# First layer of a four-layer model: attention sums spread over the block, first products of the next block at its end, and GpSimd multiplying in the routing weights of experts 9 to 15

## The chip, the core and the metric

The kernel runs on one core of one Trainium2 chip. A time is the device time of the whole program, from start to end, in microseconds. Time before: 2492.77 us, the median of 3 runs (2489.09 to 2494.6).

## What is computed

Four layers run one after the other over x, 8 sequences of 512 tokens with 128 features. Each is `x + s * silu(f)`, where s is an attention and f a feed-forward part of the same normed tokens. Only the first layer (code name layer 0) is changed:

```
xn = layernorm(x)
q, k, v = split(xn @ w_attn.T); 16 heads of 8 features
phi(a) = elu(a) + 1 = max(a, 0) + min(exp(a), 1)
y[t] = phi(q[t]) . sum_{u<=t}(phi(k[u]) v[u]) / (phi(q[t]) . sum_{u<=t} phi(k[u]) + 1e-6)
s = y @ w_proj.T
scores = sigmoid(xn @ gate_w.T); the 8 best of 16 by scores + expert_bias
combine = their scores, normed to sum 1, x 2.826, zero for the others
f = sum_e combine[e] * down_e(silu(gate_e xn) * up_e xn)  +  down_s(silu(gate_s xn) * up_s xn)
x = x + s * silu(f)
```

All 16 experts are computed for all tokens; the shared expert is number 0 of 17.

## The kernel before, in words

A block is one sequence: 512 tokens as four chunks (i = 0 to 3) of 128. `linear_moe_layer` is a hardware loop over 8 blocks (`Fori(0, B)`) on each of four engines, with an order of work written out by hand; engines meet only through semaphores that count per block. A second linear layer (layer 2) shares the helpers `linear_*` and `prep_*`, the other two layers do not.

For each chunk: TensorE's q/k/v product (line 1379, float32, 384 columns) fills one PSUM bank; ScalarE takes `e_qk` = exp (line 1286) and `v_one` = v with a row of ones (line 1287); GpSimd takes the minimum with 1 (line 1297); VectorE makes `phi` (line 1317) and `u` = phi(k) times v for 9 x 128 columns (line 1332). GpSimd splits u into `u_hi` (line 1306) and the rest `u_lo` (line 1341). TensorE's sums (line 1396) multiply both with a triangle of ones into banks 0 to 2, 6 products for chunk 0 and 12 for each later one, since the chunk before is completed. VectorE multiplies them with phi(q) to `w` (line 1354), reduces to `num` (line 1358), and divides: `den`, `den_inv`, `o` (lines 1362 to 1369). `o` is transposed (line 1408) into bank 3 and multiplied by wo (line 1795) to `s_t`.

For each expert k: TensorE computes gate(k) into bank 5 and up(k) into bank 6, each as three products of 512 columns (lines 163 to 165, `product3`, split float32r weights and tokens `xnT_hi`, `xnT_lo`). ScalarE takes `silu` (line 1536), VectorE `hid_raw` = silu x up (line 1662, here "raw"). A product with `select` (line 1753) spreads the routing weight of expert k over all partitions in bank 7, ScalarE copies it to `c_all` (line 1547), and VectorE multiplies it in: `hid` (line 1671, here "scaled"). `down(k)` (line 1729, float32) adds into bank 4. Expert 0 has no routing weight; its raw is hid. Two buffers each of silu, c_all, hid_raw and hid.

The router: eight small products (line 1766), `lg_exp` on ScalarE, then about 20 small instructions on VectorE (lines 1611 to 1641) to `c_tok`, four transposes (line 1745), the copy `c_t` on ScalarE (line 1566) and its remainder on VectorE (line 1647, "weights_lower"), which select products need.

End of a block: ScalarE's silu of bank 4 is `gate` (line 1584), GpSimd's `upd` = gate x s_t (line 1515), four transposes into bank 2 (line 1805), VectorE adds to x (line 1709). The exponential and the silu are in different function tables of ScalarE: one table load ahead of `e_qk(0)`, one ahead of the first silu of a block.

The order of work before: the end of a block holds only the q/k/v product of the next block's chunk 0. TensorE then has logits, q/k/v 1 and 2, expert 0, q/k/v 3, sums 0, expert 1, sums 1, experts 2 and 3, sums 2, experts 4 and 5, sums 3, experts 6 to 16. VectorE: phi and u of chunks 0 and 1, the whole router, phi 2 and 3, and so on. The q/k/v products use banks 3 and 4 in turn. GpSimd: minimum 0, minimum 1, u_hi 0, minima 2 and 3, u_lo 0, then u_hi and u_lo of the others, the norm's reciprocal root for the next block, upd.

## Time and profile before

| | before |
|---|---|
| median of 3 runs | 2492.77 us |
| profiled execution, its own time | 2487.62 us |
| its span | 2485.8 us |
| busy: TensorE / VectorE / ScalarE / GpSimd | 2039.2 / 1759.7 / 1071.3 / 1149.7 us |
| mean granted TensorE clock | 0.90 of full speed |

The profile is of one execution. Busy times are sums over the instructions of an engine; a product's end is modelled, and where products overlap in the pipeline the distance between two starts tells the rate, not the duration. In a timeline row the brackets at its end give the idle time of the engine before the instruction and what ended it. A granted clock of 1.00 is TensorE at 2.4 GHz, 0.50 is 1.2 GHz; a value between is the mean of a stretch that has both.

### The profile page before, as it was taken

The numbers are of one execution on the slowest core, as the hardware profiler recorded it, in microseconds if no ns is written. First come the engines' busy times: TensorE is split into PE (matmuls) and PEld (weight loads), VectorE is DVE, ScalarE is ACT, GpSimd is POOL, SyncE is SP. The second block draws the span as 40 slices with busy tenths as digits, with TensorE's granted clock in tenths as the row PEclk, the third lists the DMA queues.
The fourth block names the chain that finished last, engine by engine and source line by source line (L and its number), as shares of the span: only waits on it lengthen the run. The fifth ranks groups of instructions, "written<-read, shape, count | busy, mean of one in ns | idle before, by whom it ended". The sixth has DMA issues, their size and how long they took to land. (4 is left out here: it accounts for less than half of the span.)

```text
span 2485.8 us, 47371 instructions
## 1 busy us (share of the span) xinstructions
PE 2039.2 (82%) x12718; PEld 1522.7 (61%) x12719; DVE 1759.7 (71%) x4680; ACT 1071.3 (43%) x2211; POOL 1149.7 (46%) x1229
## 2 busy tenths in 40 slices
PE   2888888888679999999991777776699999998994
PEld 2555555565556666667991565655466666665994
DVE  5778777778687777674544867777788888886444
ACT  2433333433236555565552223232245555554663
POOL 2213332213346455453553434334277777775444
PEclk9998899988689999999995888876699999999997
DMA  7200000000110000001222000001000000000224
GB/s 249 87 0 0 0 0 0 0 0 0 47 42 14 10 10 13 10 10 46 75 68 86 0 0 0 0 0 56 37 11 11 10 10 10 10 10 25 72 69 128
DMA packets 43186, 76.09 MB, mean 31 GB/s; under 512 B 8966, under 2 KB 32646, under 8 KB 42118
## 3 DMA queue, kind: packets, MB, share of 16 engines
q1 hardware_dynamic: 29644, 52.97, 6.4%
q0 software_dynamic: 9216, 19.94, 2.4%
q10 hardware_dynamic: 4224, 2.10, 0.3%
q8 instruction: 30, 0.49, 0.1%
q14 instruction: 72, 0.59, 0.1%
HBM read 52.96 MB, written 35.00 MB: 35 GB/s over the span
## 5 line engine op out<-in xcount | busy, mean ns | idle before, releaser
L842 DVE CUSTOM_DVE_ANT_0 psum<-psum,causal_q 128x512 f32<-128x512 f32 (+3 forms) x1024 | 472.6, 521 | 94.8 <-PE psum L1059 79.2
L578 ACT ACTIVATE probs<-psum 128x384 f32<-128x384 f32 (+1 forms) x768 | 347.9, 527 | 196.6 <-PE psum L1083 194.8
L448 POOL TENSOR_SCALAR qm<-q,head_mask 16x512 fp32r<-16x512 f32 x256 | 176.8, 701 | 273.2 <-PE psum L1083 185.8
L1059 PE MATMUL psum<-k,qm 96*128 96x256 f32 (+2 forms) x1024 | 252.6, 351 | 58.5 <-DVE neg_max L842 36.1
L1059 PEld LDWEIGHTS psum<-k,qm 96*128 96x128 f32 x1024 | 171.3, 192 | 119.7 <-issue 31.9
L509 POOL DMA_INDIRECT y_rows<-probs,to_row x160 | 155.1, 969 | 192.0 <-ACT probs L647 165.7
L1083 PE MATMUL psum<-qm,k 128*128 128x256 f32 (+2 forms) x1024 | 227.8, 344 | 0.0
L439 POOL TENSOR_SCALAR qm<-q,head_mask 96x512 fp32r<-96x512 f32 x256 | 187.7, 736 | 73.7 <-DVE q L810 66.8
L1103 PE MATMUL psum<-probs,vs 128*32 128x128 f32 (+3 forms) x2048 | 194.6, 454 | 3.9 <-DVE probs L852 3.3
L1083 PEld LDWEIGHTS psum<-qm,k 128*128 128x128 f32 x1024 | 170.8, 190 | 12.3
L1536 ACT ACTIVATE silu<-psum 128x512 f32<-128x512 f32 x136 | 81.2, 597 | 224.7 <-PE psum L165 223.0
L1219 PE MATMUL psum<-wdn,probs 128*128 x1280 | 162.9, 275 | 0.0
L163 PE MATMUL psum<-xnT_hi,wup_hi 128*128 128x512 f32 x272 | 149.5, 550 | 12.4 <-DVE hid_raw L1662 12.4
L1729 PE MATMUL psum<-hid,wdn 128*128 128x512 f32 x272 | 147.2, 624 | 13.0 <-DVE hid L1671 13.0
L1219 PEld LDWEIGHTS psum<-wdn,probs 128*128 128x128 f32 x1280 | 153.2, 192 | 0.0
L463 POOL DMA_INDIRECT sorted<-tok,place x128 | 137.0, 1070 | 30.0 <-issue 27.7
L1662 DVE TENSOR_TENSOR hid_raw<-psum,silu 128x512 f32<-128x512 f32 x128 | 88.6, 692 | 84.4 <-PE psum L165 84.2
L1306 POOL TENSOR_SCALAR u_hi<-u 128x1152 fp32r<-128x1152 f32 x64 | 81.0, 1266 | 132.5 <-DVE u L1332 128.9
L842 DVE DVE_READ_ACCUMULATOR2_ANT neg_max<- 128x1 f32 x1024 | 141.9, 139 | 0.6
L457 POOL TENSOR_TENSOR probs<-probs,far 128x384 f32<-128x384 f32 x128 | 129.0, 1009 | 6.0
L1341 POOL TENSOR_TENSOR u_lo<-u,u_hi 128x1152 fp32r<-128x1152 f32 x48 | 127.1, 2647 | 3.3
L117 POOL TENSOR_SCALAR var_eps<-mean_var 128x4 f32<-128x4 f32 x18 | 3.5, 195 | 269.0 <-DVE mean_var L97 269.0
(266 smaller groups left out, 4979.6 us busy)
## 6 DMA issues: line engine op xcount, KB each, us to landing
xs<-sorted SPq DMA_DIRECT2D x84, 144.0 KB
probs<-y_rows SPq DMA_DIRECT2D x32, 256.0 KB, 4.0
wup<-l_wup SPq DMA_DIRECT2D x2, 2048.0 KB, 8.4
wdn<-l_wdn SPq DMA_DIRECT2D x2, 2048.0 KB, 8.5
y_rows<-probs,to_row POOLq DMA_INDIRECT x160, 2.2
stage<-l_wup SPq DMA_DIRECT2D x17, 128.0 KB, 2.5
x_res<-L_attn_x ACTq DMA_DIRECT2D x8, 256.0 KB, 7.0
sorted<-tok,place POOLq DMA_INDIRECT x128, 2.4
```

What stands on the lines that cost most here:

```text
L163: pe.matmul(out, w_hi, m["xnT_hi"][:, :], start=True, stop=False)
L439: pool.tensor_scalar(qm[0:96, h % QM, :], q4[0:96, gr, :].bitcast(F32), g["head_mask"][0:96, h:h + 1], 1.0, ALU.mult, ALU.mult).then_inc(s ...
L448: pool.tensor_scalar(qm[96:112, h % QM, :], q4[96:112, gr, :].bitcast(F32), g["head_mask"][96:112, h:h + 1], 1.0, ALU.mult, ALU.mult).then ...
L463: pool.indirect_dma_start(sorted_rows[:, :], bass.IndirectOffsetOnAxis(place[:, way, t:t + 1], 0), tok[:, t, :], None).then_inc(scattered, 16)
L509: pool.indirect_dma_start(y_rows[:, :], bass.IndirectOffsetOnAxis(to_row[:, u, h:h + 1], 0), y_sb[:, u, h, :], None).then_inc(y_out[u].sem ...
L578: act.activation(probs[:, h % RH, at:at + n], bank[c][:, lo:lo + n], ACT.Exp, scale=float(HD) ** -0.5).then_inc(s["probs"].sem, 1)
L842: dve.tensor_tensor_reduce(src[:, lo:lo + n], src[:, lo:lo + n], g["causal_q"][:, T - n:T], -1.0, 3e38, ALU.add, ALU.min, neg_max[:, h // ...
L1059: last = pe.matmul(out[:, lo:lo + n], qm[0:96, h % QM, i * P:(i + 1) * P], k4[0:96, gr, 0:n], start=lo == 0, stop=True, skip_group_check=True)
L1083: last = pe.matmul(bank[c][:, lo:lo + n], k4[:, gr, kb * P:(kb + 1) * P], qm[:, h % QM, T - n:T], start=False, stop=True, skip_group_check ...
L1103: last = pe.matmul(bank[6 + gr % 2][32 * j:32 * j + 32, q0:T], vs[:, gr % 2, kb, j, :], probs[:, (4 * gr + j) % RH, at:at + T - q0], start ...
L1219: last = pe.matmul(out, hid[u % 2][:, c, h * P:(h + 1) * P], wdn[:, bass.ds(e, 1), c * D:(c + 1) * D] .rearrange("p a c -> p (a c)"), star ...
L1729: pe.matmul(bank[4][:, :], wdn[:, k, :], hid[:, k % 2, :], start=k == 0, stop=k == NE - 1).then_inc(s["dn"].sem, 1)
```

## The change

- The loop runs 4 times over two bodies; `xnT_hi` and `xnT_lo` get two buffers, one for each body (only in the first layer; `m["xnT_hi"]` stays for the other). 
- The end of a block's TensorE order holds gate(0) and up(0) of the next block and three of its q/k/v products, in banks 3, 0 and 1; the fourth uses bank 4. raw(0) and silu(0) of the next block are at the end of VectorE's and ScalarE's order.
- Attention sums move to later places: after experts 4, 6, 9 and 12. The output transposes and wo move to experts 15 and 16, the norm of the next block to experts 8 to 12.
- The router is cut into `choose` and `combine`, before any `u`; GpSimd's minima all come first.
- raw and scaled are separate steps with four hid_raw buffers; scaled is on VectorE for experts 1 to 8 and 16, on GpSimd for 9 to 15.
- `linear_vector_out` is cut into sums and divide; ScalarE's silus run up to two experts ahead of the weight copies at the start.

```diff
+BY_VECTOR = (1, 2, 3, 4, 5, 6, 7, 8, 16)
+BY_GPSIMD = (9, 10, 11, 12, 13, 14, 15)
+        m["qkv_at"] = (3, 0, 1, 4)
...
+        def scaled(engine, b, k):
+            engine.wait_ge(s["hid_raw"].sem, s["hid_raw"].now(b, k + 1))
+            engine.wait_ge(s["c_all"].sem, s["c_all"].now(b, k))
+            if k >= 2:
+                engine.wait_ge(s["dn"].sem, s["dn"].now(b, k - 1))
+            else:
+                engine.wait_ge(s["dn"].sem, s["dn"].before(b, NE))
+            engine.tensor_tensor(hid[:, k % 2, :], hid_raw[:, k % 4, :], c_all[:, k % 2, :],
+                                 ALU.mult)\
+                .then_inc(s["hid_p" if k in BY_GPSIMD else "hid"].sem, 1)
...
         def _(pool):
                 linear_gpsimd_min(pool, s, m, b, 0)
                 linear_gpsimd_min(pool, s, m, b, 1)
-                linear_gpsimd_u(pool, s, m, b, 0)
                 linear_gpsimd_min(pool, s, m, b, 2)
                 linear_gpsimd_min(pool, s, m, b, 3)
-                linear_u_lo(pool, s, m, b, 0)
-                for i in range(1, NB):
+                for i in range(NB):
                     linear_gpsimd_u(pool, s, m, b, i)
                     linear_u_lo(pool, s, m, b, i)
                 prep_gpsimd(pool, s, m, b + 1)
+                for k in BY_GPSIMD:
+                    scaled(pool, b, k)
...
         def _(act):
...
+                gate_silu(b, 1)
+                gate_silu(b, 2)
...
+                gate_silu(b, 3)
+                weights(1)
+                gate_silu(b, 4)
+                weights(2)
+                gate_silu(b, 5)
+                weights(3)
+                weights(4)
+                gate_silu(b, 6)
+                weights(5)
+                weights(6)
+                gate_silu(b, 7)
+                weights(7)
+                for k in range(8, NE):
+                    gate_silu(b, k)
+                    weights(k)
+                    if k == 11:
+                        prep_scalar(act, s, m, b + 1, bank[3], "xnT")
+                        tokens_hi(b + 1, 1 - u)
...
+                gate_silu(b + 1, 0)
...
         def _(dve):
...
                 linear_vector_phi(dve, s, m, b, 0, bank)
+                choose()
                 linear_vector_phi(dve, s, m, b, 1, bank)
+                raw(b, 1)
+                combine()
                 linear_vector_phi(dve, s, m, b, 2, bank)
                 linear_vector_phi(dve, s, m, b, 3, bank)
+                linear_vector_u(dve, s, m, b, 0)
+                raw(b, 2)
+                weights_lower()
+                linear_vector_u(dve, s, m, b, 1)
+                raw(b, 3)
+                scaled(dve, b, 1)
+                raw(b, 4)
+                scaled(dve, b, 2)
+                sums(0)
+                raw(b, 5)
+                divide(0)
+                scaled(dve, b, 3)
+                scaled(dve, b, 4)
                 linear_vector_u(dve, s, m, b, 2)
+                raw(b, 6)
+                scaled(dve, b, 5)
+                sums(1)
+                raw(b, 7)
+                divide(1)
+                scaled(dve, b, 6)
                 linear_vector_u(dve, s, m, b, 3)
+                raw(b, 8)
+                scaled(dve, b, 7)
+                scaled(dve, b, 8)
+                prep_vector_stats(dve, s, m, b + 1)
+                raw(b, 9)
+                sums(2)
+                raw(b, 10)
+                divide(2)
+                prep_vector_xn(dve, s, m, b + 1)
+                raw(b, 11)
+                raw(b, 12)
+                sums(3)
+                raw(b, 13)
+                divide(3)
+                tokens_lo(b + 1, 1 - u)
+                raw(b, 14)
+                raw(b, 15)
+                raw(b, 16)
+                scaled(dve, b, 16)
+                raw(b + 1, 0)
...
         def _(pe):
...
+                queries_keys_values(b, 3)
+                gate(b, 1, u)
+                up(b, 1, u)
+                gate(b, 2, u)
+                up(b, 2, u)
...
+                gate(b, 3, u)
+                select_weights(1)
+                up(b, 3, u)
+                down(0)
+                gate(b, 4, u)
+                select_weights(2)
+                up(b, 4, u)
+                down(1)
+                sums(0)
+                gate(b, 5, u)
+                select_weights(3)
+                up(b, 5, u)
+                down(2)
+                select_weights(4)
+                gate(b, 6, u)
+                select_weights(5)
+                up(b, 6, u)
+                down(3)
+                sums(1)
...
+                down(7)
+                down(8)
+                sums(2)
+                for k in range(10, NE - 1):
+                    gate(b, k, u)
+                    select_weights(k)
+                    up(b, k, u)
+                    down(k - 1)
+                    if k == 11:
+                        prep_tensor(pe, s, m, b + 1, bank[3])
+                    if k == 12:
+                        sums(3)
+                    if k == 15:
+                        pe.wait_ge(s["xnT_hi"].sem, s["xnT_hi"].now(b + 1, 1))
                         linear_tensor_oT(pe, s, m, b, bank)
+                gate(b, 16, u)
+                select_weights(16)
...
+                up(b, 16, u)
+                down(15)
+                gate(b + 1, 0, 1 - u)
+                down(16)
+                up(b + 1, 0, 1 - u)
+                queries_keys_values(b + 1, 0)
+                queries_keys_values(b + 1, 1)
+                queries_keys_values(b + 1, 2)
...
```

## Rows read from the trace of the kernel before

**Rows 1.** Windows: length, busy us (count) of PE, PEld, DVE, ACT, POOL, clock, DMA.

```profile
37.28:636.18 598.90, 497.84 (x1826) 340.24 (x1826) 455.27 (x776) 212.74 (x399) 163.11 (x120) 0.91 0.05 22
...
265.50:287.50 22.00, 15.36 (x43) 10.74 (x43) 20.68 (x37) 5.55 (x11) 13.72 (x9) 0.61 0.00 0
287.50:303.20 15.70, 14.63 (x62) 10.76 (x61) 12.90 (x18) 4.34 (x8) 3.82 (x2) 1.00 0.00 0
303.20:336.20 33.00, 30.59 (x113) 20.05 (x113) 22.49 (x42) 14.12 (x26) 1.21 (x2) 1.00 0.00 0
```

**Rows 2.** Timeline of ScalarE: start, duration, instruction; first and last `gate` of eight.

```profile
111.76 0.60 ACT L1584 ACTIVATE gate<-psum 128x512 f32<-128x512 f32 x1 [2.21 <-PE psum L1729]
...
632.69 0.60 ACT L1584 ACTIVATE gate<-psum 128x512 f32<-128x512 f32 x1 [2.21 <-PE psum L1729]
```

**Rows 3.** Timeline, the turn from the fourth block to the fifth.

```profile
335.11 1.12 PE L1729 MATMUL psum<-hid,wdn 128*128 128x512 f32 x2 [0.86 <-DVE hid L1671]
...
336.27 0.60 ACT L1584 ACTIVATE gate<-psum 128x512 f32<-128x512 f32 x1 [2.21 <-PE psum L1729]
336.88 1.28 ACT L1550 ACT_TABLE_LOAD   x1
336.94 1.26 POOL L1515 TENSOR_TENSOR upd<-gate,s_t 128x512 f32<-128x512 f32 x1 [17.88 <-ACT gate L1584]
338.18 0.38 ACT L1286 ACTIVATE e_qk<-psum 128x256 f32<-128x256 f32 x1
...
338.26 0.66 PE L1805 MATMUL psum<-ident,upd 128*128 128x128 f32 x4 [1.38 <-POOL upd L1515]
338.46 0.38 ACT L1287 ACTIVATE v_one<-psum 128x128 f32<-128x128 f32 x1
...
339.82 0.22 ACT L1554 ACTIVATE lg_exp<-psum 128x64 f32<-128x64 f32 x1 [0.98 <-PE psum L1766]
```

**Rows 4.** Timeline, early part of the fourth block: the router's chain, the first sums.

```profile
269.39 0.39 DVE L1611 TENSOR_SCALAR lg_one<-lg_exp 128x64 f32<-128x64 f32 x1
...
272.04 1.77 DVE L1627 TENSOR_TENSOR chosen<-rest,biased 128x64 f32<-128x64 f32 x1
...
273.88 0.66 PE L1396 MATMUL psum<-u_hi,upto 128*128 128x384 f32 x1 [3.86 <-POOL u_lo L1341]
```

**Rows 5.** Timeline, the same block: VectorE and GpSimd side by side.

```profile
268.22 1.50 POOL L1297 TENSOR_SCALAR e_qk<-e_qk 128x256 f32<-128x256 f32 x1
...
278.50 0.68 DVE L1662 TENSOR_TENSOR hid<-psum,silu 128x512 f32<-128x512 f32 x1
279.10 1.35 DVE L1332 TENSOR_TENSOR u<-phi,v_one 128x1152 f32<-128x1152 f32 x1
...
280.67 1.15 POOL L1306 TENSOR_SCALAR u_hi<-u 128x1152 fp32r<-128x1152 f32 x1 [3.10 <-DVE u L1332]
...
281.90 2.63 POOL L1341 TENSOR_TENSOR u_lo<-u,u_hi 128x1152 fp32r<-128x1152 f32 x1
...
290.18 2.34 DVE L1671 TENSOR_TENSOR hid<-hid_raw,c_all 128x512 f32<-128x512 f32 x1
```

**Rows 6.** Timeline of VectorE, the sums of chunk 1 and the next raw.

```profile
292.44 1.34 DVE L1354 TENSOR_TENSOR w<-psum,phi 128x1152 f32<-128x1152 f32 x1
...
293.81 1.35 DVE L1358 TENSOR_REDUCE num<-w 128x144 f32<-128x1152 f32 x1
...
295.93 0.69 DVE L1662 TENSOR_TENSOR hid_raw<-psum,silu 128x512 f32<-128x512 f32 x1
```

**Rows 7.** Timeline of TensorE, one expert's period in the tail.

```profile
319.44 0.39 PE L1753 MATMUL psum<-c_t,select 128*128 128x512 f32 x1
...
319.67 0.40 PE L163 MATMUL psum<-xnT_hi,wup_hi 128*128 128x512 f32 x1
...
321.93 0.39 PE L1753 MATMUL psum<-c_t,select 128*128 128x512 f32 x1
```

More of the change, by code:

```diff
@@ L1526, in _, with body @@
             act.wait_ge(setup, 2)
-            with act.Fori(0, B) as b:
-                def gate_silu(k):
-                    act.wait_ge(s["gate_ps"].sem, s["gate_ps"].now(b, k + 1))
-                    if k >= 2:
-                        act.wait_ge(s["hid_raw"].sem, s["hid_raw"].now(b, k - 1))
-                    else:
-                        act.wait_ge(s["hid_raw"].sem, s["hid_raw"].before(b, NE - 1 + k))
-                    act.activation(silu[:, k % 2, :], bank[5][:, :], ACT.Silu)\
-                        .then_inc(s["silu"].sem, 1)
+            gate_silu(0, 0)
+            def body(b, u):
                 def weights(k):
@@ L1585, in _ @@
                     .then_inc(s["gate"].sem, 1)
+            with act.Fori(0, B // 2) as it:
+                body(2 * it, 0)
+                body(2 * it + 1, 1)
         @block.vector
@@ L1599, in _, with raw, body @@
             dve.wait_ge(setup, 2)
-            with dve.Fori(0, B) as b:
+            def raw(b, k):
+                dve.wait_ge(s["silu"].sem, s["silu"].now(b, k + 1))
+                dve.wait_ge(s["up"].sem, s["up"].now(b, k + 1))
+                if k == 0:
+                    dve.wait_ge(s["dn"].sem, s["dn"].before(b, NE))
+                elif k >= 5:
+                    wait_hid(dve, b, k - 4)
+                out = hid_raw[:, k % 4, :] if k else hid[:, 0, :]
+                dve.tensor_tensor(out, bank[6][:, :], silu[:, k % 2, :], ALU.mult)\
+                    .then_inc(s["hid_raw"].sem, 1)
+            raw(0, 0)
+            def body(b, u):
                 def route(n):
@@ L1605, in done, with choose @@
                     ins.then_inc(s["route"].sem, 1)
-                def router():
+                def choose():
                     dve.wait_ge(s["lg_exp"].sem, s["lg_exp"].now(b, 1))
@@ L1675, in out, with sums, divide @@
-                def out(i):
-                    linear_vector_out(dve, s, m, b, i, psum, 1e-6)
+                def sums(i):
+                    linear_vector_sums(dve, s, m, b, i, psum)
+                def divide(i):
+                    linear_vector_divide(dve, s, m, b, i, 1e-6)
                 linear_vector_phi(dve, s, m, b, 0, bank)
-                linear_vector_u(dve, s, m, b, 0)
+                choose()
                 linear_vector_phi(dve, s, m, b, 1, bank)
-                linear_vector_u(dve, s, m, b, 1)
@@ L1717, in _, with body @@
             pe.wait_ge(w_lo, NE + 1)
+            gate(0, 0, 0)
+            up(0, 0, 0)
             pe.wait_ge(s["xnT"].sem, s["xnT"].now(0, 1))
-            linear_tensor_qkv(pe, s, m, 0, 0, bank)
-            with pe.Fori(0, B) as b:
+            for i in range(3):
+                queries_keys_values(0, i)
+            def body(b, u):
                 def down(k):
@@ new lines, in select_weights, with sums @@
+                def select_weights(k):
+                    if k == 1:
+                        pe.wait_ge(s["c_lo"].sem, s["c_lo"].now(b, 1))
+                    else:
+                        pe.wait_ge(s["c_all"].sem, s["c_all"].now(b, k - 1))
+                    pe.matmul(bank[7][:, :], select[:, k - 1, :], c_t[:, :], start=True,
+                              stop=True).then_inc(s["c_ps"].sem, 1)
+                def sums(i):
+                    linear_tensor_sums(pe, s, m, b, i, bank)
@@ L1799, in _ @@
-                down(NE - 1)
+                queries_keys_values(b, 3)
[3 more added lines that the diff above has]
+                up(b, 2, u)
+                pe.wait_ge(s["route"].sem, s["route"].now(b, 16))
+                for i in range(NB):
+                    last = pe.transpose(bank[7][0:E16, i * P:(i + 1) * P], c_tok[:, i, :],
+                                        g["ident"][:, :])
+                last.then_inc(s["cT_ps"].sem, 1)
+                gate(b, 3, u)
@@ new lines, in body @@
+                up(b, 6, u)
+                down(3)
+                sums(1)
+                select_weights(6)
+                gate(b, 7, u)
+                up(b, 7, u)
+                down(4)
+                select_weights(7)
+                gate(b, 8, u)
+                select_weights(8)
+                up(b, 8, u)
+                down(5)
+                down(6)
+                gate(b, 9, u)
+                select_weights(9)
+                up(b, 9, u)
+                down(7)
+                down(8)
```

221 lines of the change are left out of this document (88 added, 133 removed).

## Prediction, made before the changed kernel was run

> **What bounds the kernel now.** I read the page first, for the span of 2485.8 us, then the layers apart by windows: the first layer takes 599 us of it, and the code that the other three layers run stays the same. In the first layer TensorE is busy for 498 us and VectorE for 455 us [rows 1], so neither is full. The layer is a loop of 8 blocks. ScalarE's `gate` (line 1584) runs once a block, eight times, first at 111.76 and last at 632.69 us, so one block takes 520.93 / 7 = 74.42 us [rows 2]. Divided at the fourth block by windows [rows 1], TensorE is busy 15.4 of 22.0 us in the early part, at a mean clock of 0.61; 14.6 of 15.7 us in the middle, and 30.6 of 33.0 us in the tail, both at 1.00. The loss is early.
>
> What TensorE needs at full clock: in the tail one expert follows the other in 321.93 - 319.44 = 2.49 us, with products 319.67 - 319.44 = 0.23 us apart [rows 7]; so seven products of 512 columns cost 1.61 and the float32 `down` 0.88 us. Call gate or up 0.69 us. Attention sums are products of 384 columns (0.175 us, an estimate by 0.23 x 384/512), 6 for chunk 0 and 12 for each other: 1.05 and 2.1 us. A float32 q/k/v product of 384 columns costs 0.66 us by the same ratio from `down`. Per block: experts 42.1, sums 7.4, q/k/v 2.6, wo 0.9, router logits 0.9 and four sets of transposes 2.1 (between `updT` at 338.26 and logits ready at 339.82, both lie [rows 3]). That is 56.0 us, 18.4 below the period. This is all that an order of work could give back; the arithmetic is unchanged.
>
> Where the 18.4 us go: at the turn of the block `down(16)` at 335.11 must be followed by ScalarE's gate at 336.27, GpSimd's `upd` at 336.94, TensorE's transposes at 338.26 (idle 1.38 us before) [rows 3]; in the early part the first sums wait 3.86 us for `u_lo`, while the router's chain on VectorE, begun at 269.39, is drawn out [rows 4], and everything runs at half clock. I also need how VectorE and GpSimd hinder each other: `hid` with both inputs in SBUF takes 2.34 us beside a `u_lo` instead of 0.69, and `chosen` 1.77 instead of the 0.22 of a small instruction; a GpSimd minimum asked for while VectorE works on `u` takes 1.50, where one alone is a third of that [rows 4, 5]. `raw` (PSUM and SBUF inputs) 0.69 and `w` stay at their lengths [rows 6].
>
> **The change, part by part.** I set T = 0 at the start of `down(16)` and follow the new order, block to block, each engine taking its instruction at the later of "free" and "released". Released means: end of the product + 0.25 to ScalarE or VectorE, + 0.05 from VectorE to TensorE, + 0.2 from VectorE to GpSimd (u to u_hi, 280.45 to 280.67 [rows 5]).
>
> 1. Products of the next block at the end. TensorE now has gate(0) before `down(16)`, then up(0), three q/k/v products: 0.88 + 0.69 + 1.98 = 3.5 us, which hides the chain to `updT` (ready at 338.26 - 335.11 = 3.15). This removes the 1.38 us wait and takes 1.38 us of gate and up out of the early part. Then updT, logits, qkv(3), gate(1), up(1): busy to T = 6.9. ScalarE is the one queued: gate at 1.16, the Exp table 1.28, e_qk(0) at 3.07, as now [rows 3]; but the logits come after q/k/v(2), so lg_exp is at 5.0, behind it three pairs e_qk and v_one (0.67 us each, 338.46 - 338.18 plus 0.39), the Silu table 1.28, and silu(1) ends only at 9.2. TensorE's gate(2) waits for it: 2.3 us idle. This wait is in the place of the one removed.
>
> 2. The router before any u. Minima are all that GpSimd does here, so `choose` is short: 2.9 us from 5.4 (269.39 to 272.04 [rows 4], plus 0.22 for an unhindered `chosen`; 12 instructions at 0.24). raw(1) follows silu(1) at 9.3, `combine` (5 x 0.24 = 1.2) ends at 11.1. TensorE transposes at 11.1. phi(2), phi(3), u(0) (1.36) to 13.1, raw(2), weights_lower to 14.3 (0.60 each, 279.10 - 278.50 [rows 5]). select(1) starts at 14.4: 2 us idle on TensorE.
>
> 3. The tie. u(1) starts 1.23 us after u(0) ends. GpSimd's u_hi(0) begins 0.22 after it, lasts 1.15, and u_lo(0) follows 0.08 later (281.90 - 280.67 - 1.15): at 1.45 [rows 5]. Case A, u_lo(0) is first: u(1) ends 2.6 us later, with the rest of it behind. Case B, u(1) is first: it ends at 15.7, and u_lo(0) at 18.35. In B scaled(1) meets u_lo(0) and ends at 18.9 (as 2.34 for 0.69), scaled(2) meets u_hi(1) and ends at 20.6, down(1) and sums(0) end at 19.8 and 20.9, w(0) and num(0) at 23.9, raw(5), divide(0), scaled(3), scaled(4), u(2) at 27.7. The sums of one chunk cost 1.37 from w to num and 2.12 from num to the next raw, now cut into 1.37 and 0.75 with raw in between [rows 6]. down(3) ends at 26.8, sums(1) at 28.9. VectorE is the slower engine all through here. raw(7) 32.9, scaled(6) 34.3, u(3) 35.5, scaled(7) 37.5 (beside u_hi(3)), scaled(8) 40.65, since u_lo(3) comes between the two: down(8) then ends at 41.6 and sums(2) at 43.7. Without that meeting it would be 2.3 less.
>
> 4. GpSimd weights experts 9 to 15. Seven multiplies of 128 x 512 leave VectorE (7 x 0.69 = 4.8 us a block) and cost 1.26 each on GpSimd, by `upd` of the same form [rows 3]. From up(k) ended to down(k) released: 0.25 + 0.69 + 0.2 + 1.26 + 0.05 = 2.45 us; TensorE meanwhile has down(k-1), gate, select, up: 2.49. It fits with nothing to spare; it costs nothing where raw(k) is prompt, and up to 1.3 us where VectorE is in a sum. For the multiply on GpSimd the trace has its own duration, 1.26 against 0.69, a ratio of 1.8. The Trainium skill ("GPSIMD Engine Reference", section "3.1 Elementwise — side-by-side cycle accounting") gives `tensor_tensor` in float32 as 1.96 times VectorE's time; by that it would be 1.35, and the late chain 0.1 us too slow per expert, 0.6 us a block; the trace's figure is used.
>
> 5. The tail, after sums(2): TensorE's work to the next `down(16)` is 22.1 us (7 gates, 7 ups, 7 selects, 7 downs, sums(3), wo, two transposes, gate(0)). Waits that I find: up(11) and up(14) for raw(10) and raw(13) behind the sums (0.35 and 0.4), down(10) 0.7, the transposes of xn 0.5, down(13) 0.6, down(14) 0.6: 3.1 us. So T' = 43.7 + 22.1 + 3.1 = 68.9 in case B, and 2.5 more in case A, 71.4. I take the middle, 70.2, as the rows tell the two apart by 0.1 us only.
>
> 6. The clock. TensorE is idle for 6 of the 12 us from T = 6.9 to 18.9, where the kernel before has half clock in about 17 of 22 us (mean 0.61: 2 x 0.39 x 22 [rows 1]). If the low stretch ends by 18, VectorE hides all but 0.7 us of it; if it lasts to 22, up(3), down(0), gate(4), up(4), down(1) and sums(0) are doubled before VectorE's chain and it costs 3. I take 1.8. Period 72.0, a gain of 2.4 us a block.
>
> 7. Around the loop: two bodies per turn, twice the code. The trace shows no idle at the loop's edge apart from data waits; nothing is charged, bounds -0.1 to +0.5 us a turn. Block 0 pays for gate(0), up(0), a Silu table (1.28) ahead of its q/k/v, at the low clock of a fresh start: +2 us once. `w`, `num`, `o` and the second linear layer are unchanged.
>
> Sum: 8 x 2.4 = 19.3 gained, 2 lost: 17 us. Against the profiled execution, 2487.6 (span 2485.8 and 1.8 around it), that is 2470. That execution is 5.2 below the median of the runs, 2492.8, so against the median it is **2475**.
>
> **Rivals.** (a) Slower: the low clock and the lock together. If u_lo(0) is first and TensorE stays at half clock up to T = 27, where it feeds w(0) and w(1), the period is 71.4 + 4.6 = 76.0, so 2493 + 8 x 1.6 + 2 = 2508. It decides from where half clock reaches past T = 25. For it speaks that the kernel before has half clock until its sums(1); against, that TensorE's longest idle time is now 2.3 us and not 3.86. (b) VectorE wins the tie and the clock holds: 68.9, so 2493 - 44 + 2 = 2451. (c) The locks miss at u_lo(3) too and VectorE's overlap is better than its pitches: 65, so 2420. (d) The gain goes missing in the tail: if GpSimd's release of down(k) takes 0.3 us more than the 2.45 worked out, seven experts lose 2.1 us, the period is 74.1 and the time 2492. For it: the chain has a margin of 0.04 us; against: the same engine answered to VectorE within 0.2 us [rows 5]. The rule in the Trainium skill, "SBUF — State Buffer", section "Who interferes with whom", is that a VectorE instruction with two SBUF inputs and a GpSimd one that reads SBUF exclude each other for the whole instruction, whoever starts first; the `hid` of 2.34 us agrees. By it the tie costs the 2.5 us between (b) and case A, and 2.3 more at scaled(8).
>
> **How the numbers follow.** Chances: forecast 0.50, (a) 0.18, (b) 0.17, (c) 0.05, (d) 0.10. A measurement of this kernel can tell about 0.2% (5 us) from no change. Forecast, (b) and (c) are faster: 0.72; (d) same, 0.10; (a) slower, 0.18. The range goes from (b), 2451 less 3 for the spread of runs, to 2502, inside (a): below it lies (c) and a piece of (b), 0.08, above it 0.12.
>
> **What would show it.** In the trace after: the time between two `gate` instructions near 72; no wait at `updT`; gate(2) waiting 2 us for silu(1); select(1) waiting for `c_t` about 2 us; u(1) of 1.36 (case B) or near 3.9 us (case A); scaled(8) of some 3 us beside u_lo(3); GpSimd's seven multiplies at 1.26; down(k) waiting little for them; half clock in some 7 us per block. I am wrong if half clock lasts 10 us or more, or if `down` waits on GpSimd in each of experts 9 to 15.

## The result, and the profile after

| | before | after |
|---|---|---|
| median, 4 runs each on one chip | 2493.68 us | 2475.34 us |
| lowest to highest | 2489.09 to 2495.9 | 2473.38 to 2476.94 |
| profiled execution, and its span | 2487.62, 2485.8 | 2476.94, 2475.0 |

The ratio is 0.993, with a 95% interval of 0.9914 to 0.9946: faster by 0.7%, 18.3 us between the medians. The forecast was 2475. The number came out; the way to it did not. Between the two profiled spans only 10.8 us lie, as the profiled execution of before was 6 us under its median and that of after 1.6 us over its own.

The page of after, its part 1 (busy us, share of the span, instructions):

```profile
PE 2055.3 (83%) x12728; PEld 1514.9 (61%) x12729; DVE 1736.6 (70%) x4625; ACT 1077.3 (44%) x2213; POOL 1231.7 (50%) x1285
```

GpSimd is busy for 82 us more and VectorE for 23 less. I divided both traces at the first and the last `upd` of the two linear layers, so that four stretches answer to each other: seven block periods of the first layer, the second layer, seven of the third, and the fourth with the end. Windows of before, columns as in [rows 1]:

```profile
112.40:633.40 521.00, 433.51 (x1596) 296.77 (x1596) 398.07 (x679) 187.24 (x350) 142.95 (x106) 0.91 0.00 0
633.40:1403.00 769.60, 640.37 (x4555) 482.37 (x4556) 504.21 (x1656) 373.84 (x787) 371.25 (x446) 0.90 0.11 35
1403.00:1705.60 302.60, 225.51 (x1023) 176.18 (x1021) 228.98 (x378) 93.60 (x161) 117.52 (x99) 0.82 0.00 0
1705.60:2485.80 780.20, 675.04 (x5317) 523.59 (x5316) 558.47 (x1830) 381.15 (x843) 495.81 (x556) 0.93 0.12 36
```

The same stretches of after:

```profile
110.00:622.00 512.00, 447.64 (x1597) 288.02 (x1596) 366.50 (x630) 190.20 (x350) 212.60 (x154) 0.93 0.00 0
622.00:1373.30 751.30, 630.99 (x4561) 478.62 (x4560) 507.68 (x1657) 374.86 (x787) 372.30 (x445) 0.91 0.11 35
1373.30:1680.10 306.80, 232.96 (x1023) 181.56 (x1021) 229.18 (x378) 92.91 (x161) 118.00 (x98) 0.80 0.00 0
1680.10:2475.00 794.90, 678.45 (x5317) 524.16 (x5316) 568.70 (x1830) 381.37 (x843) 495.99 (x556) 0.93 0.11 36
```

The first layer gained 9.0 us in seven periods and 2.4 in block 0, 11.4 in all. The other layers, whose code nobody touched, moved by -18.3, +4.2 and +14.7 us. Two of these are larger than what the first layer gained. (The third layer lies between 301.2 and 306.9 us in all the kernels of this document; its +4.2 is within that.) The first thing to explain is therefore not in the diff.

**Inside the first layer** the periods are uneven. Windows from `gate` to `gate` in after, a block inside a turn of the new loop and one that crosses its edge:

```profile
256.03:327.76 71.73, 63.15 (x229) 40.62 (x228) 52.52 (x90) 27.16 (x51) 30.39 (x22) 0.95 0.00 0
327.76:402.69 74.93, 65.13 (x229) 41.96 (x228) 52.11 (x90) 27.20 (x50) 30.36 (x22) 0.91 0.00 0
```

Four periods are 71.7 to 71.8, three (the first body of a turn) 74.9 to 75.2. Those seven give (621.36 - 109.29) / 7 = 73.15, against 74.42 before, where six periods are 74.7 to 74.9 and the last is 72.2. Timeline of after, rows of all engines picked out, the inner block first, then the edge of the loop:

```profile
256.03 0.60 ACT L1639 ACTIVATE gate<-psum 128x512 f32<-128x512 f32 x1 [0.80 <-PE psum L1845]
258.45 0.60 PE L1946 MATMUL psum<-ident,upd 128*128 128x128 f32 x4
259.20 0.69 DVE L1792 TENSOR_TENSOR x_res<-x_res,psum 128x512 f32 x1 [1.74 <-PE psum L1946]
259.80 0.42 DVE L1319 SCALAR_TENSOR_TENSOR phi<-psum,e_qk 128x256 f32<-128x256 f32 x1
263.67 0.50 PE L163 MATMUL psum<-xnT_hi,wup_hi 128*128 128x512 f32 x1 [1.68 <-ACT silu L1570]
268.68 1.36 DVE L1334 TENSOR_TENSOR u<-phi,v_one 128x1152 f32<-128x1152 f32 x1
268.70 0.50 PE L1854 MATMUL psum<-c_t,select 128*128 128x512 f32 x1 [1.94 <-DVE c_t L1732]
268.84 3.67 POOL L1343 TENSOR_TENSOR u_lo<-u,u_hi 128x1152 fp32r<-128x1152 f32 x1
271.11 1.96 DVE L1496 TENSOR_TENSOR hid<-hid_raw,c_all 128x512 f32<-128x512 f32 x1
...
274.72 2.67 DVE L1496 TENSOR_TENSOR hid<-hid_raw,c_all 128x512 f32<-128x512 f32 x1
292.15 4.42 DVE L1496 TENSOR_TENSOR hid<-hid_raw,c_all 128x512 f32<-128x512 f32 x2
293.10 2.93 POOL L1343 TENSOR_TENSOR u_lo<-u,u_hi 128x1152 fp32r<-128x1152 f32 x1
296.62 2.08 PE L1845 MATMUL psum<-hid,wdn 128*128 128x512 f32 x2 [1.89 <-DVE hid L1496]
306.36 1.13 PE L1845 MATMUL psum<-hid,wdn 128*128 128x512 f32 x2 [0.55 <-POOL hid L1496]
317.83 1.13 PE L1845 MATMUL psum<-hid,wdn 128*128 128x512 f32 x2 [0.54 <-POOL hid L1496]
...
330.82 0.69 DVE L1792 TENSOR_TENSOR x_res<-x_res,psum 128x512 f32 x1 [1.62 <-PE psum L1946]
334.06 0.42 DVE L1319 SCALAR_TENSOR_TENSOR phi<-psum,e_qk 128x256 f32<-128x256 f32 x1 [2.56 <-POOL e_qk L1299]
...
336.17 0.23 DVE L1697 TENSOR_TENSOR biased<-score,rbias 128x64 f32<-128x64 f32 x1 [0.99 <-DVE score L1695]
```

At 258.45 the transposes of `upd` start with no idle time, where [rows 3] had 1.38 us. Inside a turn of the loop `phi` follows `x_res` at once (259.20, 259.80). At its edge it comes 2.56 us after `x_res` has ended, and `biased` again 0.99 us late, behind an instruction of its own engine. The releaser that the row names, `e_qk`, had been ready since 330.65. VectorE is late there with all inputs present: together 3.5 us, and the period is 3.2 longer.

The new early part has hardly any half clock left, except behind the edge. Windows of after at the place of the 0.61 of [rows 1], inner block, then block after the edge:

```profile
260.10:282.10 22.00, 17.17 (x60) 10.64 (x58) 19.29 (x42) 9.30 (x20) 10.27 (x7) 0.92 0.00 0
...
331.80:353.80 22.00, 16.90 (x53) 10.96 (x52) 15.89 (x36) 8.11 (x17) 10.27 (x7) 0.77 0.00 1
```

### The profile page after: what moved, and what is told of

Same layout as the page of the kernel before. It is cut to its first block and busy times, and to the rows that moved or that the text cites. A ratio compares the mean times of both kernels' runs of the same rounds, so it can differ in the third digit from the quotient of the medians.

```text
span 2475.0 us, 47606 instructions
## 1 busy us (share of the span) xinstructions
PE 2055.3 (83%) x12728; PEld 1514.9 (61%) x12729; DVE 1736.6 (70%) x4625; ACT 1077.3 (44%) x2213; POOL 1231.7 (50%) x1285
## 5 line engine op out<-in xcount | busy, mean ns | idle before, releaser
L842 DVE CUSTOM_DVE_ANT_0 psum<-psum,causal_q 128x512 f32<-128x512 f32 (+3 forms) x1024 | 472.9, 521 | 79.5 <-PE psum L1059 74.8
L439 POOL TENSOR_SCALAR qm<-q,head_mask 96x512 fp32r<-96x512 f32 x256 | 188.6, 739 | 73.7 <-DVE q L810 66.8
L1845 PE MATMUL psum<-hid,wdn 128*128 128x512 f32 x272 | 158.5, 671 | 32.3 <-DVE hid L1496 22.6
L1343 POOL TENSOR_TENSOR u_lo<-u,u_hi 128x1152 fp32r<-128x1152 f32 x48 | 140.6, 2929 | 4.0
L852 DVE TENSOR_TENSOR probs<-probs,far 128x256 f32<-128x256 f32 (+1 forms) x256 | 124.1, 525 | 13.9 <-issue 10.7
```

The costliest lines, as they stand in the source:

```text
L439: pool.tensor_scalar(qm[0:96, h % QM, :], q4[0:96, gr, :].bitcast(F32), g["head_mask"][0:96, h:h + 1], 1.0, ALU.mult, ALU.mult).then_inc(s ...
L842: dve.tensor_tensor_reduce(src[:, lo:lo + n], src[:, lo:lo + n], g["causal_q"][:, T - n:T], -1.0, 3e38, ALU.add, ALU.min, neg_max[:, h // ...
L1343: engine.tensor_tensor(m["u_lo"][:, i, :], m["u"][:, i % 2, :], m["u_hi"][:, i, :].bitcast(F32), ALU.subtract).then_inc(s["u_lo"].sem, 1)
L1845: pe.matmul(bank[4][:, :], wdn[:, k, :], hid[:, k % 2, :], start=k == 0, stop=k == NE - 1).then_inc(s["dn"].sem, 1)
```

## The experiments

Ratios are to the kernel before on the same chip, with 95% intervals. The chips differ (the kernel before has medians of 2488.5 to 2493.7 us on them), so rows are compared by their ratios. Periods are those of the first layer, from `gate` to `gate`.

| | median us | ratio | period inside a turn / first of a turn |
|---|---|---|---|
| the change | 2475.34 | 0.993 (0.9914 to 0.9946) | 71.7 / 75.0 |
| e1 loop unrolled | 2442.25 | 0.9819 (0.9794 to 0.9844) | 71.5 to 71.6, the first 69.5 |
| e2 u(3) later | 2445.05 | 0.9829 (0.9817 to 0.9842) | 68.1 (the first 69.7) / 71.1 to 72.8 |
| e3 tie, one added instruction | 2475.64 | 0.9954 (0.9937 to 0.9971) | 71.7 to 71.9, one 68.4 / 74.1 to 76.2 |
| e8 tie, three added | 2476.32 | 0.9938 (0.9918 to 0.9959) | 72.0 / 73.9 to 75.6 |
| e4 no weights on GpSimd | 2455.45 | 0.987 (0.9852 to 0.9888) | 68.9 / 71.7 to 73.7 |
| e5 products in own block | 2469.51 | 0.993 (0.9917 to 0.9943) | 71.3 to 71.6, one 73.1 / 74.7 to 74.8 |
| e6 before, two bodies a turn | 2498.15 | 1.0041 (1.0028 to 1.0054) | 74.4 to 74.8 / 75.7 to 79.7 |
| e7 before, GpSimd weights | 2486.51 | 1.0001 (0.9977 to 1.0025) | 77.6 four times, 75.1 three |
| p1 before, 32 idle instructions | 2492.75 | 1.0001 (0.9985 to 1.0016) | as before |
| p2 after, 64 idle instructions | 2491.89 | 1.0001 (0.9984 to 1.0018) | 71.8 / 74.9 to 75.3 |
| c1 = e1 + e2 | 2420.83 | 0.9745 (0.9724 to 0.9765) | 67.9, one 66.0 |
| c2 = e1 + e2 + e4 | 2424.0 | 0.9716 (0.9685 to 0.9747) | 65.2, two 67.2 |

**The edge of the loop.** e1 takes VectorE's loop apart, leaving the other engines' loops:

```
-            with dve.Fori(0, B // 2) as it:
-                body(2 * it, 0)
-                body(2 * it + 1, 1)
+            for n in range(B):
+                body(n, n % 2)
```

> The changed kernel, with VectorE's loop of 4 turns over two bodies written out as 8 bodies; the other engines keep their loop. In the changed kernel the first of the two bodies takes 74.9 to 75.2 us, the second 71.7, and after x is written VectorE starts phi(0) 2.56 us late with nothing that it waits for. Theory I (instruction supply at the jump back of VectorE): all periods become 71.7, 3 turns x 3.2 = 10 us less, about 2465 us. Rival (the odd/even difference comes from TensorE's jump or from its half clock of 10 us): periods stay uneven, 2475.

Six periods became 71.5 to 71.6, the first 69.5, and the alternation ended. Timeline of e1 at the place of the late `phi`:

```profile
324.94 0.69 DVE L1792 TENSOR_TENSOR x_res<-x_res,psum 128x512 f32<-128x512 f32 x1 [1.62 <-PE psum L1945]
325.55 0.42 DVE L1319 SCALAR_TENSOR_TENSOR phi<-psum,e_qk 128x256 f32<-128x256 f32 x1
```

The stall is gone. The whole gained more than the 10 us expected: of the 33.5 us between the spans of the change (2475.0) and e1 (2441.5) 13.3 are in the first layer (last `upd` at 608.7 and not 622.0) and 18.7 in the fourth, 776.2 for 794.9. (By the ratios, which take the chips out, it is 28 us and not 33.5.)

e6 is the opposite: the kernel before, its order untouched, with VectorE's loop doubled.

```
-            with dve.Fori(0, B) as b:
+            def body(b):
                 ...
+            with dve.Fori(0, B // 2) as it:
+                body(2 * it)
+                body(2 * it + 1)
```

> The kernel before, where only VectorE's loop becomes 4 turns over two bodies; the order of work is that of before. Theory I: every second block is about 3 us longer, 3 turns x 3.2 = 10 us slower than before, about 2503, with more instruction packets in the profile. Rival (a property of the new order alone): no change, 2493.

The same stall appears in the old order. Timeline of e6 at one edge:

```profile
342.50 0.69 DVE L1709 TENSOR_TENSOR x_res<-x_res,psum 128x512 f32 x1 [3.30 <-PE psum L1809]
345.76 0.42 DVE L1317 SCALAR_TENSOR_TENSOR phi<-psum,e_qk 128x256 f32<-128x256 f32 x1 [2.57 <-POOL e_qk L1297]
```

In its seven periods e6 takes 531.3 us for 520.9, the 10 us expected. That its ratio says the same is chance: its later layers moved by -19.5, +3.9 and +14.4 us and nearly cancel.

Where VectorE stands, instructions are being fetched. The view of DMA queues has one named for instructions. For after, the window of 181 to 200 us, which holds the start of a turn, and equally that of 327 to 347:

```profile
q14 instruction: 3, 0.02, 0.4%
```

Windows 256:275 and 402:420, inside a turn, have no row of this queue; nor has before from 111 to 636 us, nor has e1 in any of the four (e1 has 9 packets over its seven periods, with no such stall). The compiled program has 202 instructions in VectorE's body before, 384 after and 391 in e6. The Trainium skill ("Advanced Engine Details and Errata", section "ISA Cache") states two cache lines of 256 instructions each; a body of 202 instructions can lie within two, one of 384 can also reach into a third, by where it begins. Three packets a turn agree with that; where the lines begin, no run here shows.

**The layers nobody touched.** If fetches cost 3 us a turn here, then loops of the later layers, whose place in VectorE's code shifts with the length of the first, may gain or lose them. Whole-kernel packets: 72 before, 90 after, 55 in e1. Two kernels only shift the code, with a semaphore increment that nobody waits for, behind the first layer's loop on VectorE: p1 is before with 32, p2 is the change with 64.

```
+            for _ in range(32):        # 64 in p2
+                dve.sem_inc(m["passed"], 1)
```

> The kernel before with 32 semaphore increments on VectorE behind its loop in the first layer, nothing else; they move the code of the later layers on VectorE by 32 instructions. Theory P (place of VectorE's code): the second layer takes 769.6 us to its mark in the kernel before and 750 to 752 in every other one run so far, although its code is the same; it has 46 instruction packets there against 20 or 21. At 718 it is fast: 18 us less in the second layer, fetches 46 to about 21, about 2 us more for the increments, so 16 less than before, 2472. Rival (the first layer's data or clock carries over): no change, 2488.

> The changed kernel with 64 semaphore increments on VectorE behind its loop in the first layer. Theory P: the fourth layer takes 794 to 796 us in the changed kernel and in those with VectorE's loop at 2086 to 2098, and 776 to 780 with it at 1901, 1905 or 2768. At 2154 it is fast: 15 to 18 us less there, 3 us more for the increments, about 13 less than the changed kernel, ratio to before 0.988; the period of the first layer stays at 73.1. Rival (what made the fourth layer shorter in the unrolled kernel is the missing loop): no change, 0.993.

Windows of p1, the second layer and the fourth:

```profile
633.90:1390.20 756.30, 631.88 (x4554) 480.56 (x4555) 506.55 (x1656) 374.34 (x787) 371.43 (x446) 0.90 0.11 35
...
1694.70:2488.50 793.80, 676.81 (x5317) 523.01 (x5316) 566.54 (x1830) 381.06 (x843) 494.97 (x556) 0.93 0.12 36
```

Windows of p2, the same:

```profile
623.00:1407.60 784.60, 647.76 (x4562) 486.36 (x4561) 505.14 (x1657) 373.76 (x787) 371.06 (x446) 0.89 0.11 34
...
1713.90:2492.70 778.80, 673.71 (x5317) 523.43 (x5316) 556.98 (x1830) 381.07 (x843) 495.94 (x556) 0.93 0.12 36
```

Packets of the instruction queue, p1 in the windows 634:1390 and 1695:2488 (first and second row), and p2 in 623:1408 and 1714:2492:

```profile
q14 instruction: 21, 0.17, 0.1%
...
q14 instruction: 48, 0.39, 0.2%
```

```profile
q14 instruction: 46, 0.38, 0.2%
...
q14 instruction: 22, 0.18, 0.1%
```

Increments that do no work turned both layers over, in opposite directions. Before and p2: second layer slow (769.6, 784.6) with 46 packets, fourth fast (780.2, 778.8) with 22. After and p1: second fast (751.3, 756.3) with 21, fourth slow (794.9, 793.8) with 47 and 48. So the place of the code costs 13 to 33 us in one layer and 14 to 16 in the other, and the sum may cancel, as in p1: ratio 1.0001. Both expectations were right for the layer that they name (756.3 and 21 packets in p1, 778.8 and 22 in p2) and wrong in the total (2472 expected and 2492.75 measured; 0.988 expected and 1.0001 measured), as each kernel's other layer turned slow. That the place is the cause is shown. Where the boundaries lie is not: lines of 256 instructions counted through VectorE's code did not foretell those other layers. Nor is the difference between the two slow second layers, 769.6 and 784.6, explained.

**Half clock, block by block.** Before periods of two orders are compared, one thing has to be taken out of them. An inner block of the change has two stretches of half clock, 3.4 us each: an early one from the wait of select(1) on, and a late one behind the wait of down(8). In single blocks one or both are missing although the waits are the same. Windows of e3's third block (the order of the change with one reduction of 0.22 us more), e1's first block, and c1's third and fourth:

```profile
256.61:325.00 68.39, 59.80 (x229) 38.76 (x228) 51.50 (x91) 27.16 (x50) 30.87 (x22) 1.00 0.00 0
```

```profile
109.22:178.72 69.50, 61.34 (x229) 39.76 (x228) 51.34 (x90) 27.15 (x50) 30.70 (x22) 0.98 0.00 1
```

```profile
244.69:312.61 67.92, 60.47 (x229) 40.04 (x228) 50.11 (x90) 27.07 (x51) 30.10 (x22) 0.97 0.00 0
312.61:378.60 65.99, 58.66 (x229) 39.15 (x228) 48.48 (x90) 27.09 (x50) 30.43 (x22) 1.00 0.00 0
```

Timeline of e3, the same block, the wait of down(8):

```profile
295.41 1.12 PE L1847 MATMUL psum<-hid,wdn 128*128 128x512 f32 x2 [1.90 <-DVE hid L1497]
```

This block of e3 has the waits of the change (1.94 us at select(1), 1.90 at down(8)), neither stretch, and lasts 68.39 us instead of 71.73. e1's first block lacks the early stretch alone, 69.50 for 71.57. In c1 the early one is the only one, and without it a block takes 65.99 for 67.92. So the early stretch costs 1.9 to 2.1 us and the late one 1.3 to 1.6. What decides whether a stretch comes is not shown: the waits alone do not. Most of the odd periods of the table are such blocks, and orders are compared below at the same stretches of half clock.

**The lock at scaled(8).** e2 puts u(3) behind scaled(7) and scaled(8), so GpSimd's u_lo(3) comes when neither multiplies.

```
-                linear_vector_u(dve, s, m, b, 3)
                 raw(b, 8)
                 scaled(dve, b, 7)
                 scaled(dve, b, 8)
+                linear_vector_u(dve, s, m, b, 3)
```

> The changed kernel, with VectorE's u(3) moved from before raw(8) to behind scaled(8). Theory L (the port that VectorE and GpSimd exclude each other from): scaled(8) waits 3 us for u_lo(3), down(8) with it, and TensorE drops to half clock for 3.4 us after it; without it 3 to 4 us less a block, 24 to 32 us in all, about 2447. Rival (VectorE's amount of work is the limit there): the wait moves to sums(3) or to the transposes of xn, gain under 8 us, 2468 to 2476.

Each block lost 3.6 us (71.73 to 68.11), and the ratio came to 0.9829. Timeline of e2, where the two `hid` now take 1.52 us together instead of 4.42, and the `down` behind them has no wait; at 363 the cover is thinner:

```profile
353.73 1.52 DVE L1496 TENSOR_TENSOR hid<-hid_raw,c_all 128x512 f32<-128x512 f32 x2
355.92 1.88 PE L1845 MATMUL psum<-hid,wdn 128*128 128x512 f32 x4
...
363.32 1.13 PE L1845 MATMUL psum<-hid,wdn 128*128 128x512 f32 x2 [1.79 <-POOL hid L1496]
```

The predicted meeting was the right one, and its price of 2.3 us too: without any half clock a block with the meeting lasts 68.39 (e3, 0.22 of it added work) and one without it 65.99 (c1). The rest of the 3.6 is the late stretch: in after, `down` at 296.62 takes 2.08 for two products, where 1.02 to 1.13 is common, and the block's mean clock is 0.95 against 0.97 in e2's inner blocks, which have only the early stretch.

**The tie.** e3 puts one, e8 three small reductions (0.22 us each, into a spare tile) ahead of u(1), to let u_lo(0) go first.

```
                 weights_lower()
+                for n in range(3):       # once in e3
+                    dve.tensor_reduce(spare[:, n, :], score[:, :, :], AX.X, ALU.add)
                 linear_vector_u(dve, s, m, b, 1)
```

> The changed kernel with one extra small reduction (128 x 64 to 128 x 4, 0.22 us) on VectorE before u(1), which makes u_lo(0) the first of the two. In the changed kernel u(1) is first, by 0.16 us, and lasts 1.36 us; u_lo(0) lasts 3.67. Theory (case A of the prediction): u(1) lasts about 3.7 us, the period grows by 2.5 us, 20 us in all, 2495. Rival (what u(1) loses, u_lo(0) and scaled(1) gain): under 0.8 us a block, 2475 to 2482.

> The changed kernel with three small reductions (0.22 us each) on VectorE before u(1); one of them left u(1) first by 0.04 us. Theory (case A of the prediction): u_lo(0) is first and lasts 2.6 us, u(1) lasts about 3.5, and the period grows by 2.5 us. Rival: what u(1) loses, scaled(1) and scaled(2) win, since u_lo(0) is out of their way: under 1 us a block.

In e3 the tie did not flip: u(1) began at 269.39 and took 1.35, u_lo(0) at 269.42 and took 3.85. 0.03 us decide it. In e8 it flipped. Timeline of e8:

```profile
271.57 2.65 POOL L1343 TENSOR_TENSOR u_lo<-u,u_hi 128x1152 fp32r<-128x1152 f32 x1
271.80 3.63 DVE L1334 TENSOR_TENSOR u<-phi,v_one 128x1152 f32<-128x1152 f32 x1
```

Windows of e8, its first block, without the early half clock, and an inner one with it:

```profile
111.64:183.71 72.07, 61.90 (x229) 40.13 (x228) 54.33 (x93) 27.16 (x51) 29.24 (x22) 0.98 0.00 1
...
258.76:330.81 72.05, 63.30 (x229) 40.63 (x228) 54.30 (x93) 27.15 (x50) 29.23 (x22) 0.95 0.00 0
```

u(1) took 3.63 instead of 1.36, as said. But the period inside a turn is 72.05, 0.3 more, and that with 0.66 us of added work in it. Of the 2.3 us that u(1) loses, the first two weightings win back 0.7 (1.39 and 2.54 us, against 1.96 and 2.67 in after). Another 1.5 are idle time that VectorE has in after and not in e8: 0.47 and 1.04 us ahead of raw(3) and raw(4), which there wait for `up` of a TensorE at half clock. So the flip is nearly free because the early half clock holds VectorE up in any case. Where that is missing, the flip costs: e8's first block takes 72.07 us and e1's first 69.50, 1.9 us more after the 0.66 of added work. The `w` of chunk 0 says the same: it starts 19.34 us after `gate` in e1's first block, 21.28 in the inner block of after, and 21.57 and 21.60 in e8 with and without the early half clock.

**GpSimd's weights.** e4 leaves all 16 on VectorE, behind each raw; e7 gives the seven to GpSimd in the old order.

```
-BY_VECTOR = (1, 2, 3, 4, 5, 6, 7, 8, 16)
-BY_GPSIMD = (9, 10, 11, 12, 13, 14, 15)
+BY_VECTOR = tuple(range(1, 17))
+BY_GPSIMD = ()
...
                 raw(b, 9)
+                scaled(dve, b, 9)
                 sums(2)
...
```

> The changed kernel with the routing weights of experts 9 to 15 multiplied in by VectorE, each behind its raw, as before; GpSimd has none. Theory G (VectorE has free time in the tail, GpSimd's 1.28 us is longer than VectorE's 0.69): within 1 us a block, 2467 to 2483. Rival (the relief of VectorE carries the gain): 2 to 3 us more a block, 2491 to 2499.

> The kernel before with this part of the change alone: GpSimd multiplies in the weights of experts 9 to 15, in the old order of work, with two hid_raw buffers as before. Theory G: no gain, since in the old tail TensorE is full (30.6 of 33.0 us) and down(k) comes one expert later; the longer multiply with two buffers costs 0 to 1 us a block, 2493 to 2501. Rival: 1 to 2 us less a block, 2478 to 2486.

e4's period is 68.84 (2.9 less), and its first layer ends at 603.0 us, 19 earlier than the change's. Windows of e4, one block inside a turn:

```profile
250.32:319.16 68.84, 60.82 (x229) 39.68 (x228) 54.35 (x97) 27.18 (x50) 21.74 (x15) 0.98 0.00 0
```

VectorE is busy 1.8 us more and the block is shorter all the same: it has room in the tail, and the multiply is needed at once by `down`. Not all of the 2.9 us is the multiply, though. e4's inner blocks have no early half clock, with the early part and the waits of the change (1.69 and 1.94 us). Against e1's first block, which lacks it too, they are 0.7 us shorter (68.84 for 69.50), and c2 and c1 below, which also differ by these weights, are 0.7 to 0.8 us apart (65.2 and 65.99 at full clock, 67.2 and 67.92 with the early stretch). That stretch is in six of c1's seven blocks and in two of c2's; whether the weights on GpSimd bring it on is not shown. In e7 the mean period rose by 2.1 us, to (650.96 - 115.25) / 7 = 76.5, so the first layer lost about 15 us in its seven periods, yet the ratio is 1.0001: its second layer took 752.5 instead of 769.6, a change that p1 shows to come from place alone. Read by the total, e7 would say that this part costs nothing. This part of the change is a loss in either order.

**The early products.** e5 puts gate(0), up(0), silu(0) and raw(0) back into their own block, behind the q/k/v product of chunk 3.

```
-                gate(b + 1, 0, 1 - u)
                 down(16)
-                up(b + 1, 0, 1 - u)
...
                 queries_keys_values(b, 3)
+                gate(b, 0, u)
+                up(b, 0, u)
                 gate(b, 1, u)
```

> The changed kernel with gate(0), up(0), silu(0) and raw(0) back in their own block, behind the q/k/v products; the three q/k/v products stay at the end of the block before. Theory E (the early products hide the chain to the update and take 1.4 us out of the early part): 1.4 to 2.8 us more per block, 11 to 22 us, 2486 to 2497. Rival (TensorE has free time in both places, ScalarE's silu(1) sets the early part): no change within 4 us of 2475.

The mean period is (619.47 - 108.00) / 7 = 73.07, no longer than the change's 73.15, and the ratio is the same. Timeline of e5:

```profile
329.13 0.66 PE L1941 MATMUL psum<-ident,upd 128*128 128x128 f32 x4
...
334.56 0.50 PE L163 MATMUL psum<-xnT_hi,wup_hi 128*128 128x512 f32 x1 [1.75 <-ACT silu L1570]
```

The q/k/v products alone cover the update, with no wait at 329.13, and the wait for silu stays at 1.75 (1.68 in the change). By the mean the rival holds. At the same stretches of half clock it does not: with both an inner block of e5 takes 73.06 us and one of the change 71.73; with the late one alone it takes 71.27 and e1's first block 69.50. So the early products are worth 1.3 to 1.8 us a block, near the 1.4 to 2.8 of theory E, and e5 makes up for them because three of its four inner blocks have one stretch and not two. Whether its order is the reason for that is not shown.

**Together.** c1 is e1 and e2; c2 is those and e4, with 44 increments as in p1 behind the layer.

> The changed kernel with both VectorE written out as 8 bodies and u(3) behind scaled(8). If theories I and L both hold and add, 10 + 24 to 32 us less: 2434 to 2442. If only I holds 2465, if only L holds 2447.

> The changed kernel with all that gained: VectorE written out as 8 bodies, u(3) behind scaled(8), the routing weights on VectorE alone, and 44 semaphore increments behind the first layer that keep the later loops of VectorE at places that were fast. The version with the first two has a ratio to before of 0.9745 and a period of 67.9 us; the weights alone gave 2.8 us a block. If they add: period 65.1, 20 us less, ratio 0.967. Rival (late u(3) has already freed the tail of GpSimd's multiplies from waiting, or VectorE is full now): ratio 0.972 to 0.977.

Windows of c2, one block:

```profile
301.80:367.04 65.24, 58.64 (x229) 38.83 (x228) 53.41 (x97) 27.09 (x50) 21.79 (x15) 1.00 0.00 0
```

c2's first layer ends at 565.3 us (c1 583.1, after 622.0), with the clock at 1.00 in five of its seven periods. The whole is not faster than c1 by more than the intervals allow: the 44 increments were to keep the later layers at fast places, and they lie badly, the second 756.6 and the fourth 794.4 with 47 packets, against 750.4 and 778.4 in c1. By these differences a luckier place would be worth some 22 us more, an estimate that was not tried. Both beat the change: 0.9745 and 0.9716.

## Why the prediction came out, and where it failed

The time was right to a microsecond and its makeup was not; that it came out is luck. Forecast: 17 us, all in the first layer. Measured there: 11.4 in the profile. The other layers, -18.3, +4.2 and +14.7, took back 0.6 of it; the 7.7 us that are left to the difference of the medians are the distances of the two profiled executions from theirs (6.1 under, 1.6 over), not a part of the change that any row shows. The step that failed is the seventh.

1. *Early products.* The mechanism was right: gate at T = 1.16 as forecast, no wait at the transposes, and gate(2) waiting for silu(1), 1.68 us (2.3 forecast). At the same half clock the products are worth 1.3 to 1.8 us a block (e5), though e5's mean does not show it.
2. *Router.* `chosen` ended at T = 8.0 (8.3 forecast), select(1) waited 1.94 us (2) and started at 13.8 (14.4).
3. *The tie.* It fell as in case B (u(1) 1.36 us), so the middle of A and B added 1.25 us that was not there. The 2.5 us between the cases were set for a TensorE that does not hold VectorE up: e8 shows 1.9 without the early half clock and 0.3 behind it, so the third and the sixth step do not add. scaled(8) ended at T = 41.7 (40.65), in the meeting foreseen, and the meeting cost the 2.3 forecast, without the half clock behind it. As for the rule cited there from the Trainium skill ("SBUF — State Buffer", section "Who interferes with whom"), the rows agree on the lock: u 3.63 beside u_lo 2.65, and u_lo 3.67 beside u.
4. *GpSimd weights, and rival (d).* The multiply took 1.28 to 1.30 (1.26), and `down` waited for it 0.55 and 0.54 us, at 306.36 and 317.83: 1.1 together, for the 1.9 charged in the fifth step at down(10), down(13) and down(14). Against the work left on VectorE it is 0.7 us a block at the same half clock (e4), so the step held and rival (d) did not come. Missing was the comparison that e4 makes: the multiplies gained nothing by leaving VectorE. (By the 1.35 us worked out there from the Trainium skill the chain would be 0.05 us too slow per expert and not 0.1, as 2.54 stands against 2.49; nothing in the sum used it.)
5. *Tail.* From the end of sums(2) at T = 46.4 (43.7 forecast; 301.25 us in the trace) to the next `down(16)` at 71.7 it is 25.3 us, against 25.2.
6. *Clock.* This is the term that was sized too small, 1.8 us charged. The walk of case B gave 68.9 without the clock, and e3's block at full clock, with the waits of the change, has 68.4. The 71.7 of an inner block contains 3.3 us of half clock: it ends scaled(8) at T = 41.7 where e3's block ends it at 39.9, and takes 4.7 us from there to the end of sums(2) where that takes 3.1. The length was forecast well, 6.8 us for 7. The early 22 us have a clock of 0.92 for 0.61. Rival (a), with half clock to T = 27, is refuted for inner blocks. Behind the loop's edge about 10 us are at half clock, what the prediction had called its own failure; the idle time there comes first.
7. *Around the loop.* "Nothing is charged", with a bound of 0.5 us a turn: measured 3.2 to 3.5 us in each of three turns, 9.9 us, more than half of the forecast gain. The argument was that the trace before shows no idle at the edge; with 202 instructions in the body it had no fetches to show there. The page of before had a row of the queue for instructions, 72 packets, none of them in the seven periods of the first layer and 68 in the second and the fourth, and I did not read it. Block 0 was said to pay 2 us and won 2.5 to its first `gate` (109.29 for 111.76); the half clock that the kernel before has from 50 to 60 us is not in after from 37 to 62, but no run tests whether that is why.

The inner period was forecast well, 72.0 for 71.7, because two errors cancel: 1.25 us too much for the tie, 1.5 too little for the clock. With the edge free, the change as it stands gives e1's 71.5.

## What to carry to other kernels

Compare two kernels layer by layer before explaining a total: here code that was not touched moved by 18 and 15 us, and the part tested by e7, a loss of 15, looked like nothing. Count an engine's instructions in a loop before doubling its body, and look at the instruction queue's packets by window; where they appear at the start of each turn, unroll or shrink. Where two engines lock each other out, ask not who wins but what waits behind: moving one operation past two short ones (e2) gave 3.6 us a block, 1.3 of it through the clock. An operation should leave the faster engine only where nobody waits for its result: GpSimd's multiplies cost 0.7 us a block in the new order and 2.1 in the old one. And compare blocks whose clock fell in the same places: a stretch of half clock more or less is 1.3 to 2.1 us here, as much as the parts that e2, e4 and e5 test.

## What was not expected of the hardware

- A doubled loop body on VectorE stalled that engine for 2.56 and 0.99 us at the start of each turn, with 3 instruction packets, and none with all eight bodies written out.
- 32 or 64 instructions without work, placed once, changed one later layer by -13 or +33 us and another by +14 or -16; the packets went between about 21 and 47 with it.
- The port between VectorE and GpSimd: which of two requests 0.03 us apart goes first moved 2.3 us onto one instruction. In the period that is 0.3 us where TensorE is at half clock behind it, and 1.9 where it is not.
- The same order with the same waits (1.94 and 1.90 us) fell to half clock twice in most blocks, once in some and in one block of e3 not at all: 71.7, 69.5 and 68.4 us.
- Open: where the boundaries of the fetched code lie, what decides whether a wait is followed by half clock, and the uneven first blocks of a turn (71.1 to 72.8 in e2, 75.7 to 79.7 in e6, with stalls of like length).
